# Cross-attention on eight cores: where the small TensorE products stand among the long ones, and a split output projection

## The chip, the cores and the metric

The kernel runs on the 8 cores of one Trainium2 chip. Each core computes one batch element with the same program and the same weights; the cores don't exchange data. The metric is the device time in microseconds of the slowest core, and the median of the runs is compared.

## The reference

Per core: `x` is 112 x 512, the context `ctx` is 375 x 512, the weights are 512 x 512, there are 16 heads of 32. All is float32.

```python
a = layer_norm(ctx, gamma, beta)                    # over the 512 features
Q = (x @ Wq.T)  -> heads;  K = (a @ Wk.T) -> heads;  V = (a @ Wv.T) -> heads
scores = einsum('bhtd,bhsd->bhts', Q, K) * 32 ** -0.5      # masked where mask is False
attn = softmax(scores)
out = einsum('bhts,bhsd->bhtd', attn, V) -> 112 x 512
return x + tanh(gate) * (out @ Wo.T)
```

## The kernel before, in words

Five engines each run a list of instructions written out by hand, and meet at semaphores. TensorE's list sets the order of the work.

**Start.** SyncE's queue issues all large loads: the keys `z` in three chunks of 128, 128 and 119 rows (the last in two pieces, of 112 and 7 rows), then blocks of 128 rows of `wk` and `wq` with `xt` in between, then `wv`, `wo` and `x`. VectorE takes mean and variance of each chunk, GpSimd the inverse deviation. ScalarE normalises chunks 0 and 1, VectorE chunk 2. TensorE transposes each chunk (`transpose_z`, L226, four transposes) and runs small products of zeros (`keep_busy`, L348) in between.

**Split operands.** For K and V each float32 operand is written as a high part (float32r) and a low rest, and a product is three float32r passes: high by low, low by high, high by high (L203, L204, L205 in `part3`). ScalarE makes the high parts of the transposed keys (`high_z`, L448) and of `wv` (L453); GpSimd makes those of `wk` (L637); VectorE makes all low parts (`low_z` L531, `low_wk` L536, `low_wv` L540). A K block (`project_k(q, k)`) is three passes of 376 columns, a V block (`project_v(c, k)`) three passes of 512 columns. The first K blocks of all q (k = 0) stand in `project_k_first`, twelve passes at L234, ordered so that what needs the low parts comes last.

**Plain float32 products.** Q (`project_q(k)`, L213: four products of 112 columns), the scores (`scores(q)`, L284: four heads side by side in the array), the probabilities times V (`times_v(q)`, L329) and the output projection (`project_out(half, q)`, L341, 256 columns) are float32 products; each shows as two TensorE records.

**Middle.** TensorE's order is: Q for k = 0, the twelve first K passes, Q for k = 1, the K blocks for k = 1, Q for k = 2 and 3, K blocks for k = 2 and 3 with `scores(0)` after the fourth of them, then V blocks with `scores(1)` after the first, `scores(2)` after the fourth and `scores(3)` after the seventh. From the eighth V block on, groups of four transposes of P (`transpose_p(q, c)`, L301) stand between V blocks. VectorE's `maxima(q)` (L555) reads the scores and frees their banks for the next `scores`; it stands behind `add_beta_k` (L545) and `low_wv` on VectorE's list. ScalarE takes the exponentials (L462) and copies Q (`copy_q`, L443), V (`copy_v`, L457) and some of the transposed P out of PSUM; the others of P go by VectorE (L566).

**End.** `times_v(3)` stands among the output products, `scale_o` (L572) divides by the sums, `residual(half)` (L579) adds `x`, and SyncE's queue stores the two halves (L175).

## Time and profile before

| what | value |
|---|---|
| times of three runs | 51.77, 51.92, 53.15 us |
| median | 51.92 us |
| the profiled execution's own time | 52.04 us |
| its span, slowest core (core 2) | 50.2 us |
| spans of all cores | 49.4 to 50.2 us |
| busy on core 2: TensorE matmuls, weight loads | 45.4 us (90%), 36.8 us (73%) |
| VectorE, ScalarE, GpSimd | 27.6 us (55%), 23.3 us (46%), 6.7 us (13%) |
| chain that ended last, core 2 | PE 72%, DMA 14%, SPq 5% |

The span runs from the first to the last instruction of one core; the run's time also holds what lies around it. A length of a TensorE record includes a modelled tail that overlaps the next record, so what one product costs is read as the distance between starts. PEld is TensorE's weight load, which runs beside the products.

### The profile page before, as it was taken

How to read it: one execution, taken by the hardware profiler on the slowest of the kernel's cores; microseconds unless marked ns; L12 is line 12 of the kernel's file. 1: busy time of each engine (PE TensorE's matmuls, PEld its weight loads, DVE VectorE, ACT ScalarE, POOL GpSimd, SP SyncE). 2: the span in 40 equal slices, each digit the busy share in tenths (PEclk: the TensorE clock that was granted, in tenths of full speed). 3: DMA queues.
4: the chain of work that ended last, by engine and by line, in shares of the span. 5: the costliest groups of instructions: out<-in, count | busy, mean ns of one | idle time of the engine just before them, and what ended most of it. 6: DMA issues, size and time to landing. Idle time of an engine off the chain costs nothing.

```text
span 50.2 us, 1056 instructions; the slowest of 8 cores (49.4 to 50.2 us)
## 1 busy us (share of the span) xinstructions
PE 45.4 (90%) x407; PEld 36.8 (73%) x407; DVE 27.6 (55%) x76; ACT 23.3 (46%) x57; POOL 6.7 (13%) x22
## 2 busy tenths in 40 slices
PE   2999979979999999999999999999999999999500
PEld 2997759769999999399386482888797878858100
DVE  0005945649993753999887392993633534602600
ACT  0635366086000739019839999299478224000000
POOL 3300484404404000000001002002020000000000
PEclk9999999999999999999999999999999999999998
DMA  0199999999999999600000000000000000000041
GB/s 0 45 302 129 210 313 302 249 331 341 274 308 336 312 284 361 220 18 0 0 0 7 0 7 0 13 0 0 0 0 0 0 13 0 0 0 0 0 131 52
DMA packets 3381, 5.72 MB, mean 114 GB/s; under 512 B 489, under 2 KB 841, under 8 KB 3376
## 3 DMA queue, kind: packets, MB, share of 16 engines
q1 hardware_dynamic: 3230, 5.65, 38.6%
q8 instruction: 3, 0.05, 0.4%
q10 hardware_dynamic: 146, 0.01, 0.2%
q14 instruction: 2, 0.02, 0.1%
HBM read 5.43 MB, written 0.23 MB: 113 GB/s over the span
## 4 chain that ended last, share of the span: by engine, by line
PE 72%; DMA 14%; SPq 5%; issue 1%; DVE 1%; DVEq 1%
DMA wq<-wqT 14%; PE banks L203 11%; PE banks L301 10%; PE banks L204 10%; PE banks L205 10%; PE banks L213 7%; PE banks L284 7%; PE banks L341 6%; PE banks L329 6%; PE banks L234 4%; SPq L165 2%; DVE rows L579 1%; SPq L181 1%; SPq L169 1%; DVEq L44 1%
## 5 line engine op out<-in xcount | busy, mean ns | idle before, releaser
L462 ACT ACTIVATE probs<-probs,nbias 112x375 f32<-112x375 f32 x16 | 9.5, 598 | 3.4 <-DVE nbias L555 3.4
L555 DVE CUSTOM_DVE_ANT_0 probs<-banks,mask_bias 112x375 f32<-112x375 f32 x16 | 7.8, 545 | 2.5 <-PE banks L284 2.5
L348 PE MATMUL banks<-zeros 128*128 128x128 bf16 x82 | 7.1, 261 | 0.9 <-POOL zeros L645 0.9
L348 PEld LDWEIGHTS banks<-zeros 128*128 128x128 bf16 x82 | 6.5, 120 | 1.2 <-POOL zeros L645 0.9
L566 DVE COPY probs_t<-banks 128x448 f32<-128x448 f32 (+1 forms) x7 | 4.4, 624 | 5.1 <-PE banks L301 5.1
L301 PE MATMUL banks<-ident,probs 112*128 112x112 f32 (+1 forms) x48 | 6.2, 262 | 0.0
L301 PEld LDWEIGHTS banks<-ident,probs 112*128 112x128 f32 (+1 forms) x48 | 5.1, 139 | 1.2 <-issue 0.3
L203 PE MATMUL banks<-wv_hi,zt_hi 128*128 128x512 f32 (+1 forms) x12 | 5.4, 448 | 0.0
L508 DVE BATCH_NORM_STATS2 stats<-z 128x6 f32<-128x512 f32 (+1 forms) x3 | 2.1, 691 | 5.0 <-DMA z<-ctx_in 5.0
L205 PE MATMUL banks<-wv_hi,zt_lo 128*128 128x512 f32 (+1 forms) x12 | 4.7, 394 | 0.0
L204 PE MATMUL banks<-wv_lo,zt_hi 128*128 128x512 f32 (+1 forms) x12 | 4.7, 394 | 0.0
L453 ACT ACTIVATE wv_hi<-wv 128x512 fp32r<-128x512 f32 x4 | 2.4, 626 | 4.4 <-DMA wv<-wvT 4.4
L213 PE MATMUL banks<-xt,wq 128*128 128x112 f32 x32 | 4.1, 276 | 0.3 <-DMA wq<-wqT 0.3
L203 PE MATMUL banks<-zt_hi,wk_hi 128*128 128x376 f32 x12 | 4.3, 355 | 0.0
L213 PEld LDWEIGHTS banks<-xt,wq 128*128 128x128 f32 x32 | 3.9, 191 | 0.4 <-issue 0.4
L204 PE MATMUL banks<-zt_lo,wk_hi 128*128 128x376 f32 x12 | 4.0, 334 | 0.0
L205 PE MATMUL banks<-zt_hi,wk_lo 128*128 128x376 f32 x12 | 4.0, 333 | 0.0
L642 POOL COPY row_inv<-inverse 112x128 f32<-112x128 f32 x4 | 1.2, 295 | 20.1 <-DVE inverse L561 20.1
L341 PE MATMUL banks<-wo,ot 128*112 128x256 f32 x16 | 3.9, 385 | 0.0
L468 ACT ACTIVATE probs_t<-banks 128x448 f32<-128x448 f32 (+1 forms) x5 | 2.7, 538 | 2.1 <-PE banks L301 2.1
L284 PE MATMUL banks<-k_sb,q_sb 32*112 32x375 f32 x32 | 3.6, 519 | 0.0
L203 PEld LDWEIGHTS banks<-wv_hi,zt_hi 128*128 128x128 f32 (+1 forms) x12 | 2.2, 186 | 1.8 <-issue 1.6
(56 smaller groups left out, 64.2 us busy)
## 6 DMA issues: line engine op xcount, KB each, us to landing
wk<-wkT SPq DMA_DIRECT2D x4, 256.0 KB, 7.6
wq<-wqT SPq DMA_DIRECT2D x4, 256.0 KB, 7.4
wv<-wvT SPq DMA_DIRECT2D x4, 256.0 KB, 9.1
wo<-woT SPq DMA_DIRECT2D x2, 512.0 KB, 10.7
z<-ctx_in SPq DMA_DIRECT2D x2, 256.0 KB, 3.9
z<-ctx_in SPq DMA_DIRECT2D x1, 224.0 KB
xt<-xT SPq DMA_DIRECT2D x1, 224.0 KB, 6.6
rows<-x SPq DMA_DIRECT2D x1, 224.0 KB, 10.8
```

What stands on the lines that cost most here:

```text
L203: nc.tensor.matmul(dst, lhs[0], rhs[0], start=first, stop=False)
L204: nc.tensor.matmul(dst, lhs[0], rhs[1], start=False, stop=False)
L205: return nc.tensor.matmul(dst, lhs[1], rhs[0], start=False, stop=last)
L213: mm = nc.tensor.matmul(banks[:, Q_BANK, T * q:T * (q + 1)], wq[:, k, 128 * q:128 * (q + 1)], xt[:, k, :], start=(k == 0 and q == 0), stop ...
L284: mm = nc.tensor.matmul(banks[0:T, S_BANKS[g], 0:S], q_sb[lanes, q, :], k_sb[lanes, q, :], start=True, stop=True)
L301: mm = nc.tensor.transpose(banks[0:WIDE[c], PT_BANKS[n], T * g:T * (g + 1)], probs[:, h, 128 * c:128 * c + WIDE[c]], ident[0:T, 0:T])
L329: mm = nc.tensor.matmul(banks[HD * g:HD * (g + 1), AV_BANKS[q], 0:T], v[0:WIDE[c], c, HD * h:HD * (h + 1)], probs_t[0:WIDE[c], q, c, T * g ...
L341: mm = nc.tensor.matmul(banks[0:T, Y_BANKS[half], 0:HALF], ot[:, q, :], wo[:, q, HALF * half:HALF * (half + 1)], start=(q == 0), stop=(q = ...
L348: nc.tensor.matmul(banks[:, WARM_BANK, 0:WARM_COLS], zeros[:, 0:128], zeros[:, :], start=True, stop=True)
L462: nc.scalar.activation(probs[:, h, 0:S], probs[:, h, 0:S], ACT.Exp, bias=nbias[:, h:h + 1], scale=-1.0, accum_out=probs[:, h, S:SE]).then_ ...
L555: nc.vector.tensor_tensor_reduce(probs[:, h, 0:S], banks[0:T, S_BANKS[g], 0:S], mask_bias[:, :], -SCALE, -SCALE * LEAST_MAX, ALU.add, ALU. ...
L566: nc.vector.tensor_copy(probs_t[0:WIDE[c], q, c, :], banks[0:WIDE[c], PT_BANKS[n], 0:PER_QUAD * T]).then_inc(pt_dve, 1)
```

## The change: what it does

- **Start.** The third key chunk is normalised in two halves of 256 features, and its transposes wait for the half that they read. The 7-row piece of this chunk is loaded from ScalarE's queue instead of SyncE's. The high part of `wk` block 0 is made by ScalarE instead of GpSimd.
- **K ahead of Q.** `project_k_first` now runs before any Q product. The sixteen Q products then stand two after it and fourteen singly between K passes.
- **Waits of K.** A K block waits for the low part of `wk` only before its third pass.
- **Scores one block later.** `scores(0)` follows one K block later, `scores(1)` to `scores(3)` one V block later each.
- **P's transposes.** Twenty of them stand singly behind V passes, from the sixth V block on. The bank of one group changes, and `copy_pt(1, 1)` stands ahead of `copy_v(2)` on ScalarE.
- **Output.** For q = 0 to 2 the output product is made of three float32r passes; GpSimd makes the high part of `wo`, VectorE its low part and both parts of `ot`. The order is (0,2), (0,3), (1,2), (1,3) at the end, and the second store is issued from ScalarE's queue.

```diff
-        PT_BANKS = (4, 1, 2, 4, 1, 2, 4, 1, 2, 4, 1, 3)
+        PT_BANKS = (4, 1, 4, 1, 2, 7, 4, 1, 2, 4, 1, 3)
         AV_BANKS = (0, 5, 6, 0)
         INV_BANK = 6
...
                 nc.tensor.matmul(banks[0:T, MASK_BANK, 0:S], ones[:, :], mask_row[:, :], start=True, stop=True).then_inc(m_done, 1)
             def transpose_z(c):
-                wait_z(pe, c)
+                if c < C - 1:
+                    pe.wait_ge(z_act, c + 1)
                 for k in range(KB):
+                    if c == C - 1 and k % 2 == 0:
+                        pe.wait_ge(z_dve, k // 2 + 1)
                     mm = nc.tensor.transpose(banks[:, Z_BANKS[k], 128 * c:128 * c + KEYS[c]],
                                              z[0:KEYS[c], c, 128 * k:128 * (k + 1)], ident[0:KEYS[c], 0:KEYS[c]])
...
                 pe.wait_ge(mask_ready, 1)
                 pe.wait_ge(bh_ready, 1)
                 pe.wait_ge(zh_ready[0], 1)
-                pe.wait_ge(wkh_pool, 1)
+                pe.wait_ge(wkh_act, 1)
                 for q in range(Q - 1):
                     part(q, wk_hi, zt_hi, True)
                 pe.wait_ge(bl_ready, 1)
...
                 for q in range(Q):
                     part(q, wk_lo, zt_hi, False)
-            def project_k(q, k):
+            def project_k(q, k, with_q=()):
                 if q == 0:
                     pe.wait_ge(zl_ready[k], 1)
+                    pe.wait_ge(wkh_pool, k)
+                cols = slice(128 * q, 128 * (q + 1))
+                bank = banks[:, K_BANKS[q], 0:SE]
+                nc.tensor.matmul(bank, wk_hi[:, k, cols], zt_hi[:, k, :], start=False, stop=False)
+                if len(with_q) > 0:
+                    project_q(*with_q[0])
+                nc.tensor.matmul(bank, wk_hi[:, k, cols], zt_lo[:, k, :], start=False, stop=False)
+                if len(with_q) > 1:
+                    project_q(*with_q[1])
+                if q == 0:
                     pe.wait_ge(wkl_dve, k + 1)
-                cols = slice(128 * q, 128 * (q + 1))
-                mm = part3(banks[:, K_BANKS[q], 0:SE], (wk_hi[:, k, cols], wk_lo[:, k, cols]),
-                           (zt_hi[:, k, :], zt_lo[:, k, :]), False, k == KB - 1)
+                mm = nc.tensor.matmul(bank, wk_lo[:, k, cols], zt_hi[:, k, :], start=False, stop=(k == KB - 1))
                 if k == KB - 1:
                     mm.then_inc(k_done, 1)
-            def project_v(c, k):
...
+            def project_v(c, k, with_p=()):
                 if c == 0:
                     pe.wait_ge(wvl_dve, k + 1)
                 if k == 0:
                     pe.wait_ge(k_ready, K_BANKS.index(V_BANKS[c]) + 1)
                 keys = slice(128 * c, 128 * c + WIDE[c])
-                mm = part3(banks[0:WIDE[c], V_BANKS[c], :], (zt_hi[:, k, keys], zt_lo[:, k, keys]),
-                           (wv_hi[:, k, :], wv_lo[:, k, :]), k == 0, k == KB - 1)
+                bank = banks[0:WIDE[c], V_BANKS[c], :]
+                nc.tensor.matmul(bank, zt_hi[:, k, keys], wv_hi[:, k, :], start=(k == 0), stop=False)
+                if len(with_p) > 0:
+                    transpose_p(*with_p[0])
+                nc.tensor.matmul(bank, zt_hi[:, k, keys], wv_lo[:, k, :], start=False, stop=False)
+                if len(with_p) > 1:
+                    transpose_p(*with_p[1])
+                mm = nc.tensor.matmul(bank, zt_lo[:, k, keys], wv_hi[:, k, :], start=False, stop=(k == KB - 1))
                 if k == KB - 1:
                     mm.then_inc(v_done, 1)
+                if len(with_p) > 2:
+                    transpose_p(*with_p[2])
...
                 if q == 0:
                     wait_pt(pe, Q - 1, 0)
-                    pe.wait_ge(wo_loaded[0], DMA)
-                if q == 2:
+                cols = slice(HALF * half, HALF * (half + 1))
+                y = banks[0:T, Y_BANKS[half], 0:HALF]
+                if q < Q - 1:
+                    pe.wait_ge(wol_dve, q + 1)
+                    pe.wait_ge(ol_ready, q + 1)
+                    part3(y, (ot_hi[:, q, :], ot_lo[:, q, :]), (wo_hi[:, q, cols], wo_lo[:, q, cols]), q == 0, False)
+                else:
                     pe.wait_ge(wo_loaded[1], DMA)
-                pe.wait_ge(o_ready, q + 1)
-                mm = nc.tensor.matmul(banks[0:T, Y_BANKS[half], 0:HALF], ot[:, q, :], wo[:, q, HALF * half:HALF * (half + 1)],
-                                      start=(q == 0), stop=(q == Q - 1))
-                if q == Q - 1:
-                    mm.then_inc(y_done, 1)
+                    pe.wait_ge(o_ready, Q)
+                    nc.tensor.matmul(y, ot[:, q, :], wo[:, q, cols], start=False, stop=True).then_inc(y_done, 1)
             def keep_busy(n):
                 for _ in range(n):
...
             transpose_z(1)
             keep_busy(FILL)
             transpose_z(2)
-            project_q(0)
             project_k_first()
-            project_q(1)
-            for q in range(Q):
-                project_k(q, 1)
-            project_q(2)
-            project_q(3)
-            project_k(0, 2)
-            project_k(0, 3)
-            project_k(1, 2)
-            project_k(1, 3)
+            project_q(0, 0)
+            project_q(1, 0)
+            project_k(0, 1, ((2, 0), (3, 0)))
+            project_k(1, 1, ((0, 1),))
+            project_k(2, 1, ((1, 1), (2, 1)))
+            project_k(3, 1, ((3, 1),))
+            project_k(0, 2, ((0, 2), (1, 2)))
+            project_k(0, 3, ((2, 2), (3, 2)))
+            project_k(1, 2, ((0, 3), (1, 3)))
+            project_k(1, 3, ((2, 3), (3, 3)))
+            project_k(2, 2)
             scores(0)
-            project_k(2, 2)
             project_k(2, 3)
             project_k(3, 2)
             project_k(3, 3)
             project_v(0, 0)
+            project_v(0, 1)
             scores(1)
-            project_v(0, 1)
             project_v(0, 2)
             project_v(0, 3)
+            project_v(1, 0)
             scores(2)
-            project_v(1, 0)
-            project_v(1, 1)
-            project_v(1, 2)
+            project_v(1, 1, ((0, 0, 0), (0, 0, 1), (0, 0, 2)))
+            project_v(1, 2, ((0, 0, 3), (0, 1, 0), (0, 1, 1)))
+            project_v(1, 3, ((0, 1, 2), (0, 1, 3)))
             scores(3)
-            project_v(1, 3)
-            transpose_p(0, 0)
-            project_v(2, 0)
-            transpose_p(0, 1)
-            project_v(2, 1)
-            transpose_p(0, 2)
-            project_v(2, 2)
-            transpose_p(1, 0)
-            project_v(2, 3)
-            transpose_p(1, 1)
-            transpose_p(1, 2)
+            project_v(2, 0, ((0, 2, 0), (0, 2, 1), (0, 2, 2)))
+            project_v(2, 1, ((0, 2, 3), (1, 0, 0), (1, 0, 1)))
+            project_v(2, 2, ((1, 0, 2), (1, 0, 3), (1, 1, 0)))
+            project_v(2, 3, ((1, 1, 1), (1, 1, 2), (1, 1, 3)))
+            transpose_chunk(1, 2)
             transpose_inverses()
-            transpose_p(2, 0)
+            transpose_chunk(2, 0)
             times_v(0)
-            transpose_p(2, 1)
-            transpose_p(2, 2)
+            transpose_chunk(2, 1)
+            transpose_chunk(2, 2)
             times_v(1)
-            transpose_p(3, 0)
-            transpose_p(3, 1)
+            transpose_chunk(3, 0)
+            transpose_chunk(3, 1)
             times_v(2)
-            transpose_p(3, 2)
+            transpose_chunk(3, 2)
             project_out(0, 0)
+            project_out(0, 1)
             project_out(1, 0)
-            project_out(0, 1)
             project_out(1, 1)
             times_v(3)
             project_out(0, 2)
+            project_out(0, 3)
             project_out(1, 2)
-            project_out(0, 3)
             project_out(1, 3)
...
                 act.wait_ge(i_done, 1)
                 nc.scalar.activation(inv_t[:, :, :], banks[:, INV_BANK, 0:Q * T], ACT.Copy).then_inc(inv_t_ready, 1)
+            def store(half):
+                cols = slice(HALF * half, HALF * (half + 1))
+                act.wait_ge(y_ready, half + 1)
+                act.dma_start(out[:, cols], rows[:, half, :]).then_inc(out_stored, DMA)
...
             copy_mask()
             normalise_z(0)
             normalise_z(1)
+            high_first_wk()
             for k in range(KB):
...
             copy_v(0)
             exps(2)
             copy_v(1)
+            copy_pt(0, 1)
             exps(3)
-            copy_pt(0, 1)
+            copy_pt(1, 1)
             copy_v(2)
-            copy_pt(1, 1)
             copy_inverses()
             copy_pt(2, 0)
             copy_pt(2, 2)
             copy_pt(3, 1)
+            store(1)
         @block.vector
...
                 dve.wait_ge(mv_ready, c + 1)
                 nc.vector.tensor_scalar(var_eps[0:KEYS[c], c:c + 1], mv[0:KEYS[c], c, 1:2], EPS, None, ALU.add).then_inc(var_ready, 1)
-            def normalise_z(c):
-                rows_c = slice(0, KEYS[c])
-                dve.wait_ge(rstd_ready, c + 1)
-                nc.vector.tensor_scalar(z[rows_c, c, :], z[rows_c, c, :], mv[rows_c, c, 0:1], rstd[rows_c, c:c + 1], ALU.subtract,
-                                        ALU.mult).then_inc(z_dve, 1)
+            def normalise_last_z(half):
+                c = C - 1
+                rows_c, cols = slice(0, KEYS[c]), slice(HALF * half, HALF * (half + 1))
+                dve.wait_ge(rstd_ready, C)
+                nc.vector.tensor_scalar(z[rows_c, c, cols], z[rows_c, c, cols], mv[rows_c, c, 0:1], rstd[rows_c, c:c + 1],
+                                        ALU.subtract, ALU.mult).then_inc(z_dve, 1)
             def low_beta():
...
                 dve.wait_ge(o_done, q + 1)
                 nc.vector.tensor_tensor(ot[:, q, :], banks[:, AV_BANKS[q], 0:T], inv_t[:, q, :], ALU.mult).then_inc(o_ready, 1)
+            def split_o(q):
+                dve.wait_ge(o_ready, q + 1)
+                nc.vector.tensor_copy(ot_hi[:, q, :], ot[:, q, :]).then_inc(oh_ready, 1)
+                dve.wait_ge(oh_ready, q + 1)
+                nc.vector.tensor_tensor(ot_lo[:, q, :], ot[:, q, :], ot_hi[:, q, :].bitcast(F32), ALU.subtract).then_inc(ol_ready, 1)
+            def low_wo(q):
+                dve.wait_ge(woh_pool, q + 1)
+                nc.vector.tensor_tensor(wo_lo[:, q, :], wo[:, q, :], wo_hi[:, q, :].bitcast(F32), ALU.subtract).then_inc(wol_dve, 1)
             def residual(half):
                 if half == 0:
...
             add_beta_k(2)
             add_beta_k(3)
             maxima(1)
+            low_wo(0)
             inverses(0)
             maxima(2)
+            low_wo(1)
             inverses(1)
+            copy_pt(0, 0)
             maxima(3)
-            copy_pt(0, 0)
+            low_wo(2)
             inverses(2)
             copy_pt(0, 2)
             copy_pt(1, 0)
             copy_pt(1, 2)
             copy_pt(2, 1)
             scale_o(0)
+            split_o(0)
             copy_pt(3, 0)
             scale_o(1)
+            split_o(1)
             copy_pt(3, 2)
             scale_o(2)
+            split_o(2)
             scale_o(3)
             residual(0)
```

## Rows read from the trace of the kernel before

**Rows 1.** The list of cores: span and granted clock of two of them.

```profile
core 2: 50.2 us, clock 0.995
...
core 4: 49.9 us, clock 1.000
```

**Rows 2.** Core 2: chain that ended last (start, length, what); then a window sum.

```profile
3.41 7.08 DMA wq<-wqT
...
10.60:46.70 36.10, 36.07 (x311) 29.02 (x312) 22.82 (x63) 18.79 (x50) 3.05 (x7) 1.00 0.29 93
```

**Rows 3.** Timeline of core 4, 10 to 12 us, all engines (start, length, engine).

```profile
10.06 0.58 PE L226 MATMUL banks<-ident,z 119*128 119x119 f32 x4
...
10.43 1.97 ACT L448 ACTIVATE zt_hi<-banks,small_sb 128x375 fp32r<-128x375 f32 x4 [1.25 <-PE banks L226]
10.47 1.05 PE L213 MATMUL banks<-xt,wq 128*128 128x112 f32 x8
11.04 0.61 DVE L531 SCALAR_TENSOR_TENSOR zt_lo<-banks,small_sb,zt_hi 128x375 fp32r<-128x375 f32 x1 [1.27 <-ACT zt_hi L448]
```

**Rows 4.** Timeline of core 2, TensorE, 16 to 19 us: Q products and K passes.

```profile
16.60 1.93 PE L213 MATMUL banks<-xt,wq 128*128 128x112 f32 x16
...
18.56 0.34 PE L204 MATMUL banks<-zt_lo,wk_hi 128*128 128x376 f32 x1
...
18.91 0.33 PE L203 MATMUL banks<-zt_hi,wk_hi 128*128 128x376 f32 x1
```

**Rows 5.** Timelines of core 2: ScalarE 18.5 to 20 us, then VectorE 20 to 24.

```profile
18.57 0.55 ACT L443 ACTIVATE q_sb<-banks 128x448 f32<-128x448 f32 x1 [0.76 <-PE banks L213]
19.01 1.14 ACT L453 ACTIVATE wv_hi<-wv 128x512 fp32r<-128x512 f32 x2
...
20.74 0.61 DVE L545 TENSOR_SCALAR k_sb<-banks 128x375 f32<-128x375 f32 x1
21.27 0.68 DVE L540 TENSOR_TENSOR wv_lo<-wv,wv_hi 128x512 fp32r<-128x512 f32 x1
21.86 0.54 DVE L555 CUSTOM_DVE_ANT_0 probs<-banks,mask_bias 112x375 f32<-112x375 f32 x1
...
23.27 0.55 DVE L555 CUSTOM_DVE_ANT_0 probs<-banks,mask_bias 112x375 f32<-112x375 f32 x1
```

**Rows 6.** Timeline of core 2, TensorE, around the second scores block.

```profile
24.00 0.39 PE L205 MATMUL banks<-wv_hi,zt_lo 128*128 128x512 f32 x1
24.32 0.90 PE L284 MATMUL banks<-k_sb,q_sb 32*112 32x375 f32 x8
...
25.49 0.39 PE L204 MATMUL banks<-wv_lo,zt_hi 128*128 128x512 f32 x1
...
26.18 0.40 PE L204 MATMUL banks<-wv_lo,zt_hi 128*128 128x512 f32 x1
```

**Rows 7.** Timeline of core 2, TensorE: transposes of P among V passes, then alone.

```profile
32.18 0.55 PE L301 MATMUL banks<-ident,probs 112*128 112x112 f32 x4
...
32.81 0.39 PE L204 MATMUL banks<-wv_lo,zt_hi 128*120 128x512 f32 x1
...
36.56 0.93 PE L301 MATMUL banks<-ident,probs 112*128 112x112 f32 x8
```

**Rows 8.** Groups by line and shape, core 2: two kinds of weight load.

```profile
L213 PEld LDWEIGHTS banks<-xt,wq 128*128 128x128 f32 x32 | 3.9, 191 | 0.4 <-issue 0.4
...
L301 PEld LDWEIGHTS banks<-ident,probs 112*128 112x128 f32 x32 | 3.5, 140 | 0.9 <-ACT probs_t L468 0.2 <-issue 0.2
```

**Rows 9.** Core 2, last stretch: ScalarE's timeline, the chain, VectorE's timeline.

```profile
36.76 0.60 ACT L457 ACTIVATE v<-banks 120x512 f32<-120x512 f32 x1 [0.99 <-PE banks L205]
...
42.76 1.73 PE banks L341 x8
...
45.27 0.27 DVE L572 TENSOR_TENSOR ot<-banks,inv_t 128x112 f32<-128x112 f32 x1 [1.67 <-PE banks L329]
46.82 0.88 DVE L579 SCALAR_TENSOR_TENSOR rows<-banks,gate_t,rows 112x256 f32<-112x256 f32 x2 [1.27 <-PE banks L341]
```

More of the change, by code:

```diff
@@ L196, in _ @@
             store(0)
-            store(1)
             sp.wait_ge(out_stored, 2 * DMA)
@@ L285, in scores, with transpose_p, transpose_chunk @@
                 mm.then_inc(s_done, 1)
-            def transpose_p(q, c):
+            def transpose_p(q, c, g):
                 n = C * q + c
-                if c == 0:
-                    pe.wait_ge(exp_ready, PER_QUAD * (q + 1))
-                if n == 0:
-                    pe.wait_ge(k_ready, Q)
-                same = [m for m in range(n) if PT_BANKS[m] == PT_BANKS[n]]
-                if same:
-                    wait_pt(pe, same[-1] // C, same[-1] % C)
-                elif PT_BANKS[n] in V_BANKS:
-                    pe.wait_ge(v_ready, V_BANKS.index(PT_BANKS[n]) + 1)
+                if g == 0:
+                    if c == 0:
+                        pe.wait_ge(exp_ready, PER_QUAD * (q + 1))
+                    if n == 0:
+                        pe.wait_ge(k_ready, Q)
+                    same = [m for m in range(n) if PT_BANKS[m] == PT_BANKS[n]]
+                    if same:
+                        wait_pt(pe, same[-1] // C, same[-1] % C)
+                    elif PT_BANKS[n] in V_BANKS:
+                        pe.wait_ge(v_ready, V_BANKS.index(PT_BANKS[n]) + 1)
+                    elif PT_BANKS[n] in S_BANKS:
+                        pe.wait_ge(max_ready, HEADS)
+                h = PER_QUAD * q + g
+                mm = nc.tensor.transpose(banks[0:WIDE[c], PT_BANKS[n], T * g:T * (g + 1)],
+                                         probs[:, h, 128 * c:128 * c + WIDE[c]], ident[0:T, 0:T])
+                if g == PER_QUAD - 1:
+                    mm.then_inc(t_done, 1)
+            def transpose_chunk(q, c):
                 for g in range(PER_QUAD):
-                    h = PER_QUAD * q + g
-                    mm = nc.tensor.transpose(banks[0:WIDE[c], PT_BANKS[n], T * g:T * (g + 1)],
-                                             probs[:, h, 128 * c:128 * c + WIDE[c]], ident[0:T, 0:T])
-                mm.then_inc(t_done, 1)
+                    transpose_p(q, c, g)
             def transpose_inverses():
@@ L659, in _ @@
             for k in range(KB):
-                high_wk(k)
+                if k > 0:
+                    high_wk(k)
+            for k in range(KB - 1):
+                high_wo(k)
             for q in range(Q):
```

46 lines of the change are left out of this document (26 added, 20 removed).

## The prediction, written before the changed kernel was run

> **What bounds the kernel now.** I read first the list of cores: the spans lie between that of core 4 and that of core 2, and the clock is whole almost everywhere [rows 1]. Then the chain of waits and a window sum of core 2 [rows 2]. The chain leaves the start through the load of `wq` block 0, and from then on every piece is TensorE's: in the 36.10 us from 10.60 to 46.70 it is busy for 36.07. No other engine comes near that (VectorE 22.8, ScalarE 18.8). So two things set the end: when this stretch begins on the slowest core, and how much TensorE time is in it. Core 2 begins at 10.6 because `wq` came late; core 4 begins at 10.47 without such a wait [rows 3], and its span of 49.9 is the more usual slowest one: with the 1.8 us that lie around the profiled span (52.04 less 50.2) it gives 51.7, close to the lowest run, 51.77. The sum is therefore made on core 4.
>
> **The start: +0.60.** Look at the order in core 4 [rows 3]. The transposes of the third key chunk start at 10.06 with no idle time before them, so they are already right behind the filler products; normalising that chunk in halves brings 0.06 at most on this core. ScalarE's first `high_z` starts at 10.43, its result is there when VectorE starts `low_z` at 11.04, 0.61 later. In between TensorE now does the first four Q products, from 10.47 on: they are the cover for this latency. With K first the cover is gone. The first K pass can start at 10.37 + 0.61 + 0.05, that is 11.03, and TensorE stands idle for about half a microsecond. Three passes of 0.175 (half of the distance over two passes in [rows 4]) end at 11.55, the next wait for `low_z`, which is there at 10.98 + 0.61 + 0.05, 11.64: another 0.1. Nine more passes end at 13.2, and four Q products, moved but not removed, cost 8 records of 0.112 (below), 0.90: 14.1. Before, the same work is 10.47 + 0.90 + 2.1 (twelve passes), 13.5. Cost 0.6. On core 2 the same sum gives nearly no loss, as its late `wq` is no longer waited for; but the slowest core counts. Bounds: nothing (core 2) to 0.7. The cut wait for `wk_lo`, the high part by ScalarE and the wait for `wk_hi` of GpSimd stand behind work that is ready earlier, and count nothing. The 7 rows on another queue free one issue of SyncE; if the key chunks land sooner this gives back part of the 0.6 (a rival).
>
> **Q products singly: 0.** Sixteen records of a Q group and one K pass take 18.56 - 16.60 = 1.96 [rows 4], less 0.17 for the pass 0.112 a record. A record streams 112 columns, as a transpose of P does, and that one comes every (0.93 - 0.55) / 4 = 0.095 [rows 7]. What differs is the weight load: 191 ns long for Q, 140 ns for the transpose [rows 8]. So the Q record is held up by a load that is longer than its stream. Set singly, the first load hides behind a K pass, but then the second record's load and the next K pass's load each stand behind a short stream, two per product as before. Fourteen products, 28 records: same price; bounds -28 x 0.017 = -0.48 (all loads hidden) and +0.5 (each product's switch shows 0.035).
>
> **P's transposes singly: +0.28.** Before, a group of four costs 32.81 - 32.18 = 0.63 less a V pass of 0.23, 0.40 [rows 7]; four such groups and one chunk in the long row (4 x 0.095 = 0.38) are 1.96. After, each of the twenty stands before a V pass, whose load is of the long kind and can start only when the transpose streams. I price it as a Q record, 0.112: 2.24. Bounds: 20 x 0.095 = 1.90 (load hidden) to 20 x 0.14 = 2.80 (the transpose's own load shows), so -0.06 to +0.84. I take 0.28 because the fourth of each group already shows it: 0.40 is more than 4 x 0.095 = 0.38. The Trainium skill, "TensorE: Matmul & The Clock Gate", section "LDWEIGHTS (loading the stationary operand)", says that a load takes as long as its columns at 1.2 GHz, 107 ns for 128 of them; the trace agrees with its 0.112, and by the page the term would be 20 x (0.107 - 0.095) = 0.24.
>
> **Scores one block later: +0.30.** A scores block costs 25.49 - 24.00 = 1.49, less two V passes, 1.03 [rows 6], wherever it stands, and it waits for nothing now. But `copy_q` now comes only after the last K block with Q products in it, and much is queued behind it. On ScalarE: `high_wv(2)`, starting 19.01 - 18.57 = 0.44 after it. On VectorE: `low_wv(2)`, which waits for that, and behind it `add_beta_k(1)`, `low_wv(3)`, `maxima(0)` [rows 5]. Now the chain from the last Q record: 0.28 record, 0.04, 0.44, 0.63 (`high_wv`; 1.14 for two, with overlap), 0.04, then on VectorE 0.59 (21.27 to 21.86), 0.53 (20.74 to 21.27), 0.59, three steps to the fourth maximum 1.41 (21.86 to 23.27), 0.55 and 0.05 to TensorE: 5.15. `scores(1)` needs those four. TensorE comes there after the record 0.11, a K pass 0.17, K(2,2) 0.52, scores 1.03, three K blocks 1.57, two V blocks 1.38 (a V pass is (26.18 - 25.49) / 3 = 0.23), 0.1 to the switch: 4.88. A stall of 0.3, where before there was none. Bounds 0 to 0.6. `scores(2)` and `scores(3)` find their maxima done: between them lie 2.1 of V blocks and more, and a set of maxima is 1.9 behind the scores' end. The three `low_wo` (0.6 each, as `low_wv`) fall in VectorE's idle time between the sets (it is busy for 22.8 of 36.1 us, [rows 2]), `split_o` (two operations no longer than `scale_o`, 0.27 [rows 9]) in the idle time between the copies of P. `copy_pt(1, 1)` now precedes `copy_v(2)` (0.60 long, [rows 9]) and twelve transposes, 1.13, are left between V's end and `times_v(0)`: 0.54 for the copy and 0.60 fill that; nothing or 0.1.
>
> **Output products: -0.49.** Eight records take 1.73 in the chain, 0.216 each, 0.432 a product [rows 9]. A float32r pass of 256 columns I scale from V's (0.23 for 512: 0.115) and K's (0.175 for 376: 0.119): three are 0.345 to 0.357. Six products save 0.45 to 0.52. The parts of `ot` and `wo` are ready before their pass. **The end: 0.** `residual(0)` and `(1)` now run back to back [rows 9]; `y(0)` comes earlier but `y(1)` does not, and it sets the last store. The Trainium skill, "Trainium Kernel Development and Optimization", section "Key Constraints", says that issuing from several engines saves only issue time. Bounds -0.2 to 0.
>
> **Sum.** 49.9 + 0.60 + 0.28 + 0.30 - 0.49 = 50.6 us of span, plus 1.8: 52.4 us, against a median of 51.92 (profiled 52.04). It is 0.9% more. About 2%, 1.04 us, is what a measurement of this kernel can tell from no change, so 50.9 and 53.0 are the borders.
>
> **Rivals.** (a) The start costs nothing: the key chunks land sooner without the small piece in SyncE's queue, the transposes come up by the half microsecond, and TensorE's idle time lies before 10.4. For it: on core 4 the first `high_z` comes only at 10.43, long after TensorE could have used it; against: the fillers end only at 10.0 [rows 3], so more than the third chunk would have to move. Then 51.8, and 51.5 without the stall at `scores(1)`. (b) Loads hide after all behind the long passes: TensorE fetches the next weights early enough that a single short record costs only its stream, 0.095. That gives -0.34 for P and -0.48 for Q: 51.6. For it: the first transpose behind a V pass needs no extra time; against: 0.40 for four. The Trainium skill, "TensorE: Matmul & The Clock Gate", section "Step-by-step: what each phase is for", says that loads are pulled ahead of running matmuls; by it alone this would be the result. Both (a) and (b) give 50.9 or less, faster. (c) Slower: each switch between the float32r passes and the float32 records costs extra on TensorE, as the load of the other kind is not taken ahead. The place is the K and V blocks, 14 + 20 switches; from 0.016 each it passes 53.0, at 0.03 it gives 53.4. For it: the V pass behind the scores is late in [rows 6]; against: K passes next to Q in [rows 4] show none. (d) The change does less than it says: no wait is removed in the middle, as TensorE had none; that is part of the forecast. (e) The idle time at 10.4 lets the clock fall; it is whole over the long stretch [rows 2], and no row shows what a gap of this length does to it, so it gets a small share of (c)'s chance.
>
> **Chances.** Forecast, 51.9 to 53.0: 0.55. (a) alone 0.12, (b) alone 0.12, both 0.06. (c) and (e) 0.15. The range takes in (a) and (b) alone and the near part of (c): 51.3 to 53.1. Faster by over 2%: 0.08 (both, and a little of each); slower by over 2%: 0.16; within 2%: 0.76.
>
> **What would show it.** In the changed profile: an idle time of 0.4 to 0.6 on TensorE at the first L234-like pass, on most cores, released by ScalarE; single transposes at 0.11 from start to start of the next pass beyond 0.23; VectorE waiting for `wv_hi` before `low_wv(2)`, and TensorE idle 0.3 before the second scores; an output pass every 0.115. I am wrong if TensorE starts K by 10.6 on all cores, or if a Q or P record costs under 0.10 or over 0.13.

## The result and the profile after

The changed kernel is slower: 54.27, 54.28, 56.06 and 56.09 us, a median of 55.17, against 52.34 for the kernel before (51.77 to 53.15, four runs). The ratio is 1.047, with an interval of 1.040 to 1.053. It compares the two faster runs of each kernel, as every ratio below leaves out runs that lie more than 1.5% above the fastest of their kernel or in which one half of the chip ran at a lower clock. The forecast was 52.4, in a range of 51.3 to 53.1.

The profiled execution took 54.27 us. Its list of cores (span, granted clock) stands against [rows 1]:

```profile
core 3: 52.5 us, clock 0.958
core 4: 52.3 us, clock 1.000
core 5: 51.7 us, clock 1.000
...
core 7: 50.8 us, clock 0.991
```

Five cores lie between 50.6 and 50.9, near the 50.6 of the forecast. Cores 3 and 4 are 1.4 us and more behind them, core 5 about one. So there are two questions: what makes some cores late, and what the other five gained and lost.

**Where core 3 loses its time.** Its chain of waits (start, length, what), where [rows 2] had `wq` at the head:

```profile
1.86 3.67 DMA mask_u<-mask
...
5.55 0.53 ACT mask_row L440
...
6.55 2.52 PE banks L372 x28
9.07 0.85 PE banks L223 x4
...
11.96 0.57 ACT zt_hi L471
12.53 0.25 issue
12.78 2.36 PE banks L231 x12
```

The chain begins at the load of the mask, 375 bytes. Its conversion on ScalarE (L440) releases the product that spreads it over the rows (L215, `spread_mask`), and behind that stand 28 of the small products of zeros (L372) and all transposes. Now TensorE in the timeline of core 3 up to 10 us (the last column, where there is one, is the idle time before and what ended it):

```profile
0.93 3.50 PE L372 MATMUL banks<-zeros 128*128 128x128 bf16 x36 [0.93 <-POOL zeros L701]
...
6.21 0.33 PE L215 MATMUL banks<-mask_row,ones 1*112 1x375 bf16 x1 [1.78 <-ACT mask_row L440]
...
6.48 2.59 PE L372 MATMUL banks<-zeros 128*128 128x128 bf16 x28
...
8.86 1.06 PE L223 MATMUL banks<-ident,z 128*128 128x128 f32 x4
```

and of core 7, the same rows and the first K pass:

```profile
0.93 4.02 PE L372 MATMUL banks<-zeros 128*128 128x128 bf16 x36 [0.93 <-POOL zeros L701]
...
6.21 0.33 PE L215 MATMUL banks<-mask_row,ones 1*112 1x375 bf16 x1 [1.26 <-ACT mask_row L440]
...
6.48 1.74 PE L372 MATMUL banks<-zeros 128*128 128x128 bf16 x28
...
8.05 0.61 PE L223 MATMUL banks<-ident,z 128*128 128x128 f32 x4
...
11.14 0.94 PE L231 MATMUL banks<-zt_hi,wk_hi 128*128 128x376 f32 x4 [0.63 <-ACT zt_hi L471]
```

On both cores TensorE stands still for over a microsecond and resumes at 6.21. The same 28 products then take 2.59 us on core 3 and 1.74 on core 7. The window sums of core 3 (columns: stretch, length, busy time and count of PE, PEld, DVE, ACT, POOL, granted clock, DMA share, GB/s) say why:

```profile
6.50:7.10 0.60, 0.60 (x12) 0.60 (x12) 0.30 (x1) 0.52 (x2) 0.42 (x2) 1.00 1.06 344
7.20:8.80 1.60, 1.60 (x19) 1.60 (x17) 0.94 (x5) 1.60 (x3) 0.55 (x1) 0.50 1.09 270
9.00:10.50 1.50, 1.50 (x13) 1.44 (x12) 0.30 (x1) 0.00 (x0) 0.00 (x0) 0.50 1.04 307
10.60:12.00 1.40, 1.40 (x20) 1.31 (x18) 0.00 (x0) 0.05 (x1) 0.29 (x1) 1.00 0.97 331
```

TensorE is busy all the time, but from 7.2 to 10.5 us the granted clock is 0.50 and the products come at half the pace: the lower level, 1.2 GHz instead of 2.4. On this core the clock thus fell about a microsecond after the wait. Core 4 is the other late one, and it got there differently:

```profile
0.93 4.02 PE L372 MATMUL banks<-zeros 128*128 128x128 bf16 x36 [0.93 <-POOL zeros L701]
5.80 0.53 PE L215 MATMUL banks<-mask_row,ones 1*112 1x375 bf16 x1 [0.85 <-ACT mask_row L440]
6.26 3.17 PE L372 MATMUL banks<-zeros 128*128 128x128 bf16 x28
```

Its 28 products take 0.113 us each, and so do the 36 ahead of the wait (4.02 us, 0.112 each). The clock didn't fall here: it was at the lower level before the wait and stayed there for all 28. (The clock column of the window sums reads 1.00 for core 4 from 1.00 to 4.60 us, where 35 products take 3.60 us, and again from 6.30 to 9.00, although the same product takes 1.74 / 28 = 0.062 us on core 7; for this core it is the pace that tells the level.) Core 7 ran its 36 products at the lower level too, but after its wait it is at the upper one. Core 3 had gone up before its wait: its 36 take 3.50 us. So the same kind of gap was followed by three different things, and which of them comes is not settled. Core 3 starts K at 12.78, core 4 at 12.49. The first K pass starts at 10.66 to 11.63 elsewhere; 11.03 was forecast.

The mask was late because of its place. ScalarE's queue on core 3:

```profile
0.73 0.41 ACTq L503 DMA_DIRECT2D small_sb<-small  x1
1.17 0.66 ACTq L504 DMA_DIRECT2D z<-ctx_in  x1
1.86 0.24 ACTq L505 DMA_DIRECT2D mask_u<-mask  x1
```

Before, the mask was issued second, at about 1.15; its product stood at 4.44 to 5.03. Now the 7-row piece of the keys is ahead of it, and the product stands at 5.14 to 6.70. In the kernel before TensorE doesn't wait for it (0.08 us at most), and yet some cores run a part of the 28 products slowly. Core 4 of it, TensorE:

```profile
4.88 0.56 PE L221 MATMUL banks<-mask_row,ones 1*112 1x375 bf16 x1
5.37 2.11 PE L348 MATMUL banks<-zeros 128*128 128x128 bf16 x28
```

Here the lower level of the first products simply lasts into the 28. It does on four cores (1.87 to 2.11 us instead of 1.74), at most 0.4 us. With the wait the lower level can last through all 28 (core 4) or come back (core 3), and the wait's own length is added. Core 5 shows that length alone: its product starts at 6.70, its 28 take 1.74 us, and its first K pass starts at 11.63.

**The work behind the start.** From the first of the third chunk's transposes to the end of the span, core 4 of the kernel before takes 49.9 - 10.06 = 39.8 us. Core 7 after takes 50.8 - 9.94 = 40.9, core 3 52.5 - 11.57 = 40.9, core 5 51.7 - 10.43 = 41.3. That is +1.1, +1.1 and +1.5, where the forecast had 0.60 + 0.28 + 0.30 - 0.49 = +0.69. It divides so (on core 4 before and most cores after; the first stretch holds one K block more than before, 0.52, the second a V block in place of a K block, 0.18, the third one V block less, 0.70):

| stretch (TensorE, starts) | before | after |
|---|---|---|
| third chunk's transposes to the first scores | 10.26 | 11.76 |
| first to second scores | 3.78 | 4.24 (core 5: 4.64) |
| third scores to the first `times_v` | 10.75 | 10.33 |
| first `times_v` to the last output record | 8.55 | 8.27 |
| last output record to the end of the span | 3.34 to 3.48 | 3.15 to 3.26 |

The second scores, answering to [rows 6], core 7, then core 5:

```profile
21.70 0.90 PE L299 MATMUL banks<-k_sb,q_sb 32*112 32x375 f32 x8
...
25.94 0.90 PE L299 MATMUL banks<-k_sb,q_sb 32*112 32x375 f32 x8 [0.20 <-DVE nbias L590]
```

```profile
22.18 0.90 PE L299 MATMUL banks<-k_sb,q_sb 32*112 32x375 f32 x8
...
26.82 0.90 PE L299 MATMUL banks<-k_sb,q_sb 32*112 32x375 f32 x8 [0.60 <-DVE nbias L590]
```

TensorE waits for the last maximum, as the forecast had it from [rows 5]. VectorE's list ahead of it on core 7:

```profile
22.11 0.69 DVE L575 TENSOR_TENSOR wv_lo<-wv,wv_hi 128x512 fp32r<-128x512 f32 x1 [2.22 <-ACT wv_hi L476]
22.72 0.60 DVE L580 TENSOR_SCALAR k_sb<-banks 128x375 f32<-128x375 f32 x1
...
23.84 0.54 DVE L590 CUSTOM_DVE_ANT_0 probs<-banks,mask_bias 112x375 f32<-112x375 f32 x1
```

### The profile page after: what moved, and what is told of

The parts are those of the page before. It is cut to its first block, busy times and chain, and to the rows that moved or that the text cites. A ratio compares the mean times of both kernels' runs of the same rounds, so it can differ in the third digit from the quotient of the medians.

```text
span 52.5 us, 1085 instructions; the slowest of 8 cores (50.6 to 52.5 us)
## 1 busy us (share of the span) xinstructions
PE 46.1 (88%) x413; PEld 38.1 (73%) x413; DVE 30.7 (59%) x86; ACT 23.7 (45%) x58; POOL 8.1 (16%) x24
## 4 chain that ended last, share of the span: by engine, by line
PE 72%; DVE 8%; DMA 7%; ACT 4%; ACTq 2%; issue 1%
PE banks L318 10%; PE banks L372 7%; DMA mask_u<-mask 7%; PE banks L207 6%; PE banks L277 6%; PE banks L351 6%; PE banks L299 5%; PE banks L283 5%; PE banks L280 5%; PE banks L231 4%; DVE probs L590 4%; PE banks L223 3%; PE banks L259 3%; PE banks L256 3%; PE banks L264 2%; DVE wv_lo L575 2%
## 5 line engine op out<-in xcount | busy, mean ns | idle before, releaser
L318 PE MATMUL banks<-ident,probs 112*128 112x112 f32 (+1 forms) x48 | 8.7, 263 | 0.0
L372 PE MATMUL banks<-zeros 128*128 128x128 bf16 x82 | 7.8, 276 | 0.9 <-POOL zeros L701 0.9
L372 PEld LDWEIGHTS banks<-zeros 128*128 128x128 bf16 x82 | 7.3, 129 | 1.2 <-POOL zeros L701 0.9
L207 PE MATMUL banks<-xt,wq 128*128 128x112 f32 x32 | 5.8, 267 | 0.0
L207 PEld LDWEIGHTS banks<-xt,wq 128*128 128x128 f32 x32 | 5.7, 190 | 0.0
L283 PE MATMUL banks<-wv_hi,zt_lo 128*128 128x512 f32 (+1 forms) x12 | 5.3, 442 | 0.0
L280 PE MATMUL banks<-wv_lo,zt_hi 128*128 128x512 f32 (+1 forms) x12 | 5.3, 441 | 0.0
L259 PE MATMUL banks<-zt_lo,wk_hi 128*128 128x376 f32 x12 | 4.7, 390 | 0.0
L563 DVE SCALAR_TENSOR_TENSOR zt_lo<-banks,small_sb,zt_hi 128x375 fp32r<-128x375 f32 x4 | 2.4, 602 | 3.3 <-ACT zt_hi L471 3.3
L575 DVE TENSOR_TENSOR wv_lo<-wv,wv_hi 128x512 fp32r<-128x512 f32 x4 | 2.7, 685 | 2.2 <-ACT wv_hi L476 2.2
```

Of the source, the lines that this page charges most:

```text
L207: mm = nc.tensor.matmul(banks[:, Q_BANK, T * q:T * (q + 1)], wq[:, k, 128 * q:128 * (q + 1)], xt[:, k, :], start=(k == 0 and q == 0), stop ...
L259: nc.tensor.matmul(bank, wk_hi[:, k, cols], zt_lo[:, k, :], start=False, stop=False)
L280: nc.tensor.matmul(bank, zt_hi[:, k, keys], wv_lo[:, k, :], start=False, stop=False)
L283: mm = nc.tensor.matmul(bank, zt_lo[:, k, keys], wv_hi[:, k, :], start=False, stop=(k == KB - 1))
L318: mm = nc.tensor.transpose(banks[0:WIDE[c], PT_BANKS[n], T * g:T * (g + 1)], probs[:, h, 128 * c:128 * c + WIDE[c]], ident[0:T, 0:T])
L372: nc.tensor.matmul(banks[:, WARM_BANK, 0:WARM_COLS], zeros[:, 0:128], zeros[:, :], start=True, stop=True)
```

## The experiments

The first theory for the late cores: the queue of ScalarE is in order, the mask comes late behind the piece, TensorE waits, and the clock is at the lower level behind the wait. The rival: the lateness stems from the changed order of TensorE's work (K ahead of Q), or is luck.

**e1, the mask ahead of the piece.** In the changed kernel:

```
             act.dma_start(small_sb ...)
-            act.dma_start(z[EVEN:..., C - 1, :], ...)
             act.dma_start(mask_u ...)
+            act.dma_start(z[EVEN:..., C - 1, :], ...)
```

> The changed kernel with one line moved: on ScalarE's queue the mask is loaded ahead of the 7-row piece of the keys, no longer behind it. Theory M (the mask lands late behind that piece, its product on TensorE holds the 28 warm-up products behind it, and on some cores the clock is at half level afterwards): the mask lands at 3.5 to 4.1 us again instead of 4.5 to 6.0, its product starts by 5.0, no core shows a half-level clock before 45 us, the first K pass is at 10.6 to 11.1 on all cores, slowest span 50.2 to 50.8, time 52.0 to 52.6, ratio to the kernel before 0.995 to 1.01. Rival P (K ahead of Q and the other parts cost it all, the mask is incidental): first K pass still up to 12 us on some core, time 54 or more.

Measured: 54.14 to 54.38 us in four runs, ratio 1.033 (1.022 to 1.043), where 52.0 to 52.6 was expected. The mask landed between 3.57 and 4.16 as expected, yet cores 2 and 7 are late (52.4 and 51.9). Core 2:

```profile
4.74 0.20 ACT L454 ACTIVATE gate_t<-small_sb 128x1 f32<-128x1 f32 x1 [1.41 <-DMA small_sb<-small]
...
4.95 0.50 ACT L440 ACTIVATE mask_row<-mask_u 1x375 bf16<-1x375 uint8 x1
...
5.59 0.53 PE L215 MATMUL banks<-mask_row,ones 1*112 1x375 bf16 x1 [0.64 <-ACT mask_row L440]
...
6.05 3.17 PE L372 MATMUL banks<-zeros 128*128 128x128 bf16 x28
```

Here another small load, `small`, is late, and ScalarE works on it first. TensorE waits 0.64 us, and the 28 products behind the wait run at half the pace, as on core 4 above. The order of the two loads is thus not the whole cause: whatever delays the mask product can cost the same.

**e2, the piece alone.** The kernel before with only the 7-row load moved:

```
-                sp.dma_start(z[EVEN:..., C - 1, :], ...)      # SyncE's queue
+            act.dma_start(z[EVEN:..., C - 1, :], ...)         # ScalarE's, ahead of the mask
```

> The kernel before with one part of the change alone: the 7-row piece of the keys is loaded from ScalarE's queue ahead of the mask. Theory M: mask lands at 4.5 to 6.0 us, its product at 5.2 to 6.7, first Q product 0.3 to 2 us later than now on the worst core, slowest span 51 to 52, time 53 to 54, ratio 1.02 to 1.035. Rival P: within 0.5% of the kernel before.

Measured: 54.38, 55.04, 54.89, 54.93 and 54.08; no ratio is on record. By the rule of the ratios 54.08 alone is left, against 52.24, 52.60 and 52.81 of the kernel before in the same session: +1.5 us. By all runs it is 54.89 against a median of 53.06, +1.8. The mask landed at 4.24 to 6.45. Of the three late cores (spans 52.0, 52.6 and 52.4), 5 and 7 are late behind the wait for the mask, core 5 so:

```profile
6.76 0.33 PE L220 MATMUL banks<-mask_row,ones 1*112 1x375 bf16 x1 [1.96 <-ACT mask_row L420]
...
7.02 2.39 PE L347 MATMUL banks<-zeros 128*128 128x128 bf16 x28
```

Core 6, the slowest, is late for another reason. Its 28 products take 1.74 us, but the third chunk of the keys reaches VectorE at 8.31 only, TensorE waits for it, and its clock is at 0.50 from 11.2 to 14.5:

```profile
10.98 0.94 PE L225 MATMUL banks<-ident,z 119*128 119x119 f32 x4 [1.96 <-DVE z L521]
```

Whether the moved piece has a part in that is not shown. Still, this one moved load, with Q ahead of K as before, costs 1.5 to 1.8 us of the 2.4 by which the changed kernel is slower. The rival that the changed order alone makes cores late falls.

**e3, the mask's product later.** The load stays behind the piece; only the product goes behind the warm-up, in the changed kernel:

```
-            spread_mask()
             keep_busy(28)
             ...
+            spread_mask()            # TensorE
...
-            copy_mask()
             normalise_z(0)
             normalise_z(1)
+            copy_mask()              # ScalarE
```

> The changed kernel with the late mask kept, but nothing waits for it early: its product stands behind all 64 warm-up products on TensorE and its copy behind the two normalisations on ScalarE. Theory M with the wait on TensorE as its means: mask still lands at 4.5 to 6.0, TensorE has no idle time at 5 to 6 us, clock whole, first K pass 10.6 to 11.2, time 52.1 to 52.8, ratio 0.995 to 1.015. If instead the late landing works through ScalarE (its mask row stands ahead of the normalisations) the first transposes stay at 7.8 and later and the time is over 53.3. Rival P: 54 or more.

Measured: 52.79, 53.04 and 53.33 (two more runs of 57 us are left out), ratio 1.013 (0.986 to 1.039). In the profiled run the spans are 50.4 to 51.0 on all eight cores, none late, although the mask still lands at 4.3 to 5.9. TensorE of core 7:

```profile
0.93 5.55 PE L372 MATMUL banks<-zeros 128*128 128x128 bf16 x64 [0.93 <-POOL zeros L701]
...
6.41 0.36 PE L215 MATMUL banks<-mask_row,ones 1*112 1x375 bf16 x1
```

The warm-up runs through: on the eight cores its 64 products end at 6.4 to 7.5 us, where in the changed kernel the last of them ends at 7.1 to 9.4. What was wrong is that TensorE waits for the mask early, and the pace behind the wait. ScalarE's own wait for the load is not it: the conversion of the mask (L440) still stands ahead of its two normalisations, and only the copy behind TensorE's product moved; core 3's chain above runs through the 28 products, not through ScalarE's normalisations. The 1.1 us left against the kernel before's 49.9 of span are in the main the terms of the sum, measured by the next four.

**e4, Q as cover again.** e1 with the four first Q products ahead of `project_k_first`:

```
+            for q in range(Q):
+                project_q(q, 0)
             project_k_first()
-            project_q(0, 0)
-            project_q(1, 0)
-            project_k(0, 1, ((2, 0), (3, 0)))
+            project_k(0, 1)
```

> The mask first as in the first kernel of this call, and in addition the four Q products of k = 0 ahead of the first K passes again, the other twelve where the change put them. The prediction's start term (0.6 us: TensorE idle between the last key transpose and the first K pass) says: 0.4 to 0.6 us less than the first kernel, slowest span 49.7 to 50.2, time 51.5 to 52.1, ratio 0.985 to 0.995. The rival that the cover is worth nothing: the same time as the first kernel within 0.1 us.

Measured: median 53.89, ratio 1.016 (0.990 to 1.043) by the runs of 53.22 and 53.52, where 51.5 to 52.1 was expected: some cores are late at the start, as in e1 (28 products in 3.17 us on cores 5 and 7). From the third chunk's transposes to the first scores, four cores (1, 3, 5, 7) take 10.89 to 10.91, against 11.76 after. The cover is worth 0.87 us, not 0.60. The other four keep little or nothing of it: cores 0 and 6 wait for `wq` (0.66 and 0.25 us), as the forecast had it for core 2 of the kernel before, core 2 for low parts of `wk`, and core 4 runs at the lower clock after a wait of 1.89 us for late keys.

**e5, two high parts of `wv` ahead of `copy_q`** (on e3):

```
-            copy_q()
             high_wv(2)
             high_wv(3)
+            copy_q()
```

> The changed kernel with the late mask product of the third kernel, and on ScalarE's list the last two high parts of wv ahead of the copy of Q instead of behind it. Read on the distance from the first record of the first scores block to that of the second (4.24 us on most cores of the changed kernel, up to 4.64). My theory (low_wv and the maxima queue behind the copy of Q on VectorE, and the second scores wait): the distance falls to 3.9 to 4.0 on all cores and the rest stays, so 0.3 to 0.7 us less between the third key transposes and the last output product. Rival (the second scores block costs what it costs, no stall): 4.2 stays.

Measured: one run, 52.43 us. From the first to the second scores on core 7:

```profile
21.41 0.90 PE L299 MATMUL banks<-k_sb,q_sb 32*112 32x375 f32 x8
...
25.38 0.90 PE L299 MATMUL banks<-k_sb,q_sb 32*112 32x375 f32 x8
```

3.97 us (3.96 to 3.97 on all cores), and no wait is shown. Against 4.24 after on cores 0, 3, 4 and 7, the stall was 0.28; on the other four it was 0.38 to 0.68. The theory of the chain behind `copy_q` holds.

**e6, P in fours again** (on e3):

```
-            project_v(1, 1, ((0, 0, 0), (0, 0, 1), (0, 0, 2)))
-            project_v(1, 2, ((0, 0, 3), (0, 1, 0), (0, 1, 1)))
-            project_v(1, 3, ((0, 1, 2), (0, 1, 3)))
+            project_v(1, 1); transpose_chunk(0, 0)
+            project_v(1, 2)
+            project_v(1, 3); transpose_chunk(0, 1)
...                                                   # V blocks (2, 0) to (2, 3) likewise
```

> The changed kernel with the late mask product, and P's twenty single transposes put together again in groups of four behind V blocks of the same stretch. Read on the distance from the first record of the third scores block to the first product of P with V: 10.28 to 10.33 us in the changed kernel. If a single costs 0.112 to 0.116 against 0.099 in a group of four, it falls by 0.25 to 0.35. If switching costs nothing (loads hide), it stays within 0.05 or rises.

Measured: one run, 52.79. Third scores and first `times_v` on core 7, of e6 and then of e3:

```profile
29.01 0.90 PE L299 MATMUL banks<-k_sb,q_sb 32*112 32x375 f32 x8
...
39.08 0.79 PE L351 MATMUL banks<-probs_t,v 128*32 128x112 f32 x24
```

```profile
39.19 0.79 PE L351 MATMUL banks<-probs_t,v 128*32 128x112 f32 x24
```

10.07 against 10.33 us (10.32 on this core, whose third scores start at 28.87 in e3): twenty single transposes cost 0.26, 0.013 each.

**e7, the old order at the end** (on e3): the last products are (0,2), (1,2), (0,3), (1,3).

```
             project_out(0, 2)
-            project_out(0, 3)
             project_out(1, 2)
+            project_out(0, 3)
             project_out(1, 3)
```

> The changed kernel with the late mask product, and the last four output products in the old order (third of both halves, then the fourth of both). In the changed kernel the fourth product of the first half stands right behind its third and its first record comes with a distance that is about 0.18 us too long: it waits for scale_o(3). If so, the distance from the first product of P with V to the last output record falls from 8.27 to 8.05 to 8.15 us; if the term is TensorE's own, it stays.

Measured: one run, 53.6 us. Core 7 is late at the start: VectorE gets its first keys at 5.48 us only, and TensorE waits 1.69 us for them, which the late mask product can't help. From the first `times_v` to the last output record 8.10 to 8.11 against 8.27. The tail grows from 3.15 to 3.25, so about 0.07 is left of the 0.17. Where it comes from stands in the changed kernel on core 7, in place of [rows 9]'s eight equal records:

```profile
46.37 0.28 PE L199 MATMUL banks<-wo_hi,ot_lo 128*112 128x256 f32 x1
46.60 0.66 PE L368 MATMUL banks<-wo,ot 128*112 128x256 f32 x2
```

L368 needs `ot` of q = 3 and comes 0.23 behind the pass ahead of it, not 0.12: in this order only three passes stand between `times_v(3)` and it, and `scale_o(3)` ends at 46.46 only. That is 0.11 of the 0.17; for the rest there is no row.

**e8, e11: the kernel before with the mask's product late** (the edit of e3). It asks whether the kernel before pays for the early wait too.

> The kernel before with one edit that is no part of the change: the mask product behind all warm-up products, its copy behind ScalarE's two normalisations. Theory (TensorE's wait for the mask at 5 us is a risk in the kernel before too, on some cores of some executions the clock then stays at half level into the transposes): no core with a start of the transposes after 8 us, spans 49.4 to 50.0, time 51.4 to 52.0 in nearly every execution, ratio 0.975 to 0.99. Rival (the kernel before doesn't suffer from it): ratio 0.995 to 1.005.

Measured: 52.15 and 52.36, besides 56.85 and 57.23; all runs of the kernel before in that session took 56.8 to 57.6, so this says nothing of a ratio. Repeated as e11:

> The kernel before with the late mask product once more, since the runs of the kernel before were disturbed in the last call. Same expectation: ratio 0.975 to 0.995, slowest span 49.8 to 50.6 in each undisturbed run, against 50.2 to 51.5 of the kernel before.

Measured: 52.05, 52.08 and 52.10 (and 55.84), ratio 0.990 (0.981 to 0.999), with the kernel before at 52.15 to 52.92 in that session. The gain of 1% is under the 2% that can be told from no change in one comparison, and its interval comes near to 1.

**e10, the piece and the late product**, e2 with the edit of e3:

> The second kernel (the kernel before with the 7-row piece on ScalarE's queue ahead of the mask), now with the mask product behind the warm-up products. Theory (the piece costs only through TensorE's wait for the mask): mask still lands at 4.2 to 6.5, but slowest span 50.2 to 50.8, time 52.0 to 52.6, within 0.5% of the kernel before with the late mask alone, and 1.5 us or more below the 54.1 to 55.0 of the second kernel. Rival (the piece also makes the keys or the weights late): 53 or more.

Measured: nine runs of 52.05 to 52.81, median 52.39 (and 56.91), ratio 0.994 (0.989 to 1.000), though the mask lands at 4.28 to 6.51. With TensorE not waiting for it, the moved piece goes from a loss of 1.5 to 1.8 us (e2) to none against the kernel before. Against e11, the fair partner, as it has the late product and the load where it was, 0.3 us is left (52.39 to 52.08, 0.6%, where 0.5% at most was expected). That shows the cause of the larger part: the piece costs through TensorE's early wait. Whether the 0.3 is the piece's own cost or noise is open.

**e9, the best of it: the kernel before, the late product and the output in parts,** the last in the old order:

```
+                if q < Q - 1:
+                    part3(y, (ot_hi..., ot_lo...), (wo_hi..., wo_lo...), q == 0, False)
+                else: ...            # the float32 product, as before
```

> A version put together from what the runs have shown: the kernel before, with the output products of the change (three float32r passes for q = 0 to 2, low_wo and split_o in VectorE's gaps) in the old order at the end, and the mask product behind the warm-up products with its copy behind ScalarE's normalisations. My theory: from the first product of P with V to the last output record 8.05 to 8.15 us instead of 8.55, nothing else longer, so 36.0 from the third key transposes to the end instead of 36.46, and no core starting late: 0.4 us less than the kernel before with the late mask alone, 0.5 to 1.2 less than the kernel before, ratio 0.98 to 0.99. Rival (low_wo and split_o make VectorE late for the scores or the copies of P): the stretch stays at 36.4 or more.

Measured: 51.51 to 52.16 in five runs (and 56.43), ratio 0.985 (0.978 to 0.993): better than the kernel before, though by less than the 2% above, and than the changed one. Against e11 it gains 0.2 us of median (51.88 to 52.08), half of the 0.4 expected. Core 7 at both ends of the stretch:

```profile
38.55 0.69 PE L331 MATMUL banks<-probs_t,v 128*32 128x112 f32 x20
...
46.00 1.02 PE L348 MATMUL banks<-wo,ot 128*112 128x256 f32 x4
```

8.10 us from the first `times_v` to the last record (the fourth of the last row starts 0.65 behind its first), where the kernel before takes 8.55: -0.45 for six products. From the last record to the end it takes up to 0.1 more than before (3.41 to 3.47).

## Why the prediction was wrong

**The failed step** is "The 7 rows on another queue free one issue of SyncE", which it priced at nothing, with a gain as its only rival. It looked at the queue that the load left and not at the one that it came to: on ScalarE's queue it stands ahead of the mask, the mask's product stands on TensorE ahead of 28 products and all transposes, and behind that wait at 5 to 6 us some cores run at the lower clock. By itself the moved load costs 1.5 to 1.8 us of the 2.4 (e2), and without TensorE's early wait about 0.3, if anything (e10 against e11). Of the 1.9 us by which core 3's span passes the forecast, 1.5 are its late third transposes (11.57 against 10.06), 0.4 the terms below.

**Rival (e)** named the falling clock but placed it at 10.4, as a part of (c)'s chance. The place was 5 us earlier. On core 3 the clock fell; on core 4 it had not yet risen. Core 7 has a similar gap and the upper level behind it: why was not settled, only that without the gap (e3) none of the eight was late.

**The start, +0.60:** right in kind, measured 0.87 (e4). A part of the difference is the restart: the chain shows 0.25 us between ScalarE's end and the first K pass, where the sum had 0.05. The K pass is released by ScalarE on the late and on the punctual cores, as forecast.

**Q singly, 0:** the stretch up to the first scores grew by 1.50. Of it 0.87 is the cover and 0.52 the K block that now stands ahead of them; 0.11 is left for the twelve products that e4 too leaves single, 0.009 each. Small, inside the bounds. No run did this alone, and two of the fourteen are in the 0.87.

**P singly, +0.28:** measured 0.26 (e6). Right, also against rival (b), by which it would have been a gain, and against (c): it put 0.016 and more for each switch on top of the 0.28, and nothing came on top.

**Scores later, +0.30:** measured 0.28 on four cores (e5). The forecast's order of waits is what VectorE's rows show. Missed was what the other four show, up to 0.68 on core 5, by contention (last section). **Output, -0.49:** -0.45 (e9), a pass every 0.12 as forecast. But the new order was put at nothing and costs 0.17 of it (e7), of which the tail gives 0.1 back. **The end, 0:** the last record to the end is shorter by 0.1 to 0.2, at the end of the bounds.

**Rival (a)**, the start without loss, and **(b)** did not occur. Of **(d)** the forecast's part is borne out: TensorE had no wait in the middle to remove. Without the failed step, e3 gives 52.79 to 53.33: still above the forecast, but partly in its range. The mechanisms of the middle were known, but their sum was too small by 0.4 on cores 3 and 7 (+1.1 measured, +0.69 forecast): 0.27 more at the start, 0.11 at Q and 0.21 at the output products, less 0.1 to 0.2 at the end.

## What to carry to other kernels

When a load is moved, price it on the queue that it comes to: list what is issued behind it there, and follow each to the engine that waits for it, to TensorE above all. At this start, where all eight cores load at once, the mask's landing varies by 2 us between cores (4.24 to 6.45 in e2), so its use should stand where it can be that late; here moving one product of 0.33 us behind the warm-up made the kernel before 1% faster (ratio 0.990, interval 0.981 to 0.999). And an operation that covers a latency is worth the latency with the restart behind it, not its own length alone.

## What the runs showed of the hardware that was not expected

**A short wait can have a long price.** Every profiled run here starts at the lower level: the first products take 0.112 us each. Where no wait stood in the warm-up (e3), the 64 products were done by 7.5 us on all cores. Behind a wait of 0.3 to 2.4 us the next 28 products took 2.39 to 3.17 us instead of 1.74 on some cores, some because the clock fell, some because it had not risen yet. On others, with gaps of similar length (0.3 to 1.75 us), they took 1.74. A lower level alone is no sign of the wait: without one the 28 took up to 2.43 us (e1, core 0).

**VectorE and GpSimd slow each other.** Core 5 after, first VectorE, then GpSimd:

```profile
22.59 1.09 DVE L575 TENSOR_TENSOR wv_lo<-wv,wv_hi 128x512 fp32r<-128x512 f32 x1 [2.22 <-ACT wv_hi L476]
```

```profile
22.52 0.62 POOL L693 TENSOR_SCALAR wo_hi<-wo 128x512 fp32r<-128x512 f32 x1 [0.41 <-DMA wo<-woT]
```

VectorE's `low_wv` takes 1.09 instead of 0.69 when GpSimd's high part of `wo`, itself new with this change, has just begun. On core 7 VectorE begins first (22.11) and keeps its 0.69, and GpSimd's operation takes 0.99 instead of 0.62 (22.29). Who starts first isn't held up. It shows in the distance between the first two scores: 4.24 us where `low_wv(2)` takes 0.69, and 4.34, 4.38, 4.54 and 4.64 on cores 1, 6, 2 and 5, where it takes 0.79, 0.83, 0.99 and 1.09. The Trainium skill, "SBUF — State Buffer", section "SBUF: two separate sides", says the same: a VectorE operation with two SBUF inputs and a GpSimd operation share a port pair, and whichever starts first keeps it for its whole length. The trace agrees in direction with both rows; the delay of 0.40 is less than the 0.55 of GpSimd's operation that was left.
